# Sorted expert rows on one core: the low halves loaded by a transposing transfer instead of turned on TensorE

## The chip, the cores and the metric

The kernel runs on one core of one Trainium2 chip. The metric is the device time of one execution in microseconds; each kernel is timed in several runs and the median is given. Engines are called PE (TensorE), DVE (VectorE), ACT (ScalarE), POOL (GpSimd) and SP (SyncE), as in the profile.

## The reference

An attention-like layer and a mixture of experts over 16 x 512 = 8192 tokens of width 128:

```python
h = tanh(ln(x) @ W1.T + b1);  s = h @ w2.T + b2;  e = exp(s - max(s))
ctx = cumsum(e * ln(x)) / cumsum(e)
x = x + ln(tanh(concat(ctx, ln(x)) @ Wc.T + bc))
n = ln(x)
logits = -sum((n - keys)**2) + n @ rw.T + rb            # 16 experts
topv, topi = top_k(logits, 4);  w = softmax(topv)
hidden = gelu(n @ w1[e].T + b1[e])                      # 512 wide
fused = sum over the 4 chosen e of w * (hidden @ w2[e].T + b2[e])
x = x + ln(fused)
```

## The kernel before

The attention stage goes over the 16 batches and ends, for each token and each of its four experts, with a scatter: POOL's indirect DMA (L649) writes the token's row into `dispatch`, a table in HBM with one region per expert. A row is 144 words of 32 bits: 128 words that hold the normed token as two float16 halves of its value (`HI` and `LO`, 128 numbers each, whose sum is the number), and 16 words of expert numbers, destinations and weights. 224 of the 256 scatters come before the expert stage; 32 are spread between the sends of its first 96 tiles.

The expert stage works through 136 tiles of 256 rows (`SLOTS`), 128 with one expert each and 8 whose two halves may have different experts. For a tile n, with buffer q = n % 4 and u = q % 2:
- SP loads its 256 rows into `rows2[q]` (L557; in the last eight tiles as two halves, L597), after the tile that used the buffer before has been turned on PE and matched on DVE (L555, L556).
- PE turns the rows (`turn`, L1208): four transposes of 128x128 float16, two of the high and two of the low halves, into a PSUM bank; ACT copies them to `xT16[u]` (L927).
- PE's `up` computes the 512 hidden numbers as 12 matmuls of 256 columns (L1226 to L1228): high weights by high rows, high by low, low by high. ACT applies gelu (L919), DVE splits the result in two float16 parts (L1778, L1780), PE's `down` multiplies with the second weights in 24 matmuls (L1242 to L1246).
- DVE compares the expert numbers (`head`, L1794, L1787) and takes weights and destinations (`choice`, L1801, L1803). ACT weighs the two halves of the result into one of four result buffers (L935, twice per tile), and POOL sends them to `expert_out` by two indirect DMAs (L657). Before DVE's choice and ACT's weighing for a tile, the sends of the tile four before must have landed.

Each engine has its own written order. In a round of PE stand `turn(n+3)`, `up(n+2)`, `down(n)`; in one of DVE `head(n+2)`, the splits of n and `choice(n)`; in one of ACT the copy for n+3, gelu for n+2 and the weighing of n. The credits of the semaphores let each run ahead as far as buffers allow. During the first sixteen tiles SP also writes a blank pad for one expert between two loads (L561). After the expert stage the four results of each token are gathered, summed, normed and added.

Of the kernel before, what the change touches and what calls it, by code (L numbers as in the profile page):

```python
# [14 lines left out]
P = 128  # L15
# [27 lines left out]
HI, LO = 0, D  # L43
# [126 lines left out]
def build(nc, x, W1, b1, w2, b2, Wc, bc, keys, fw1, fb1, fw2, fb2, rw, rb, out):  # L170
# [7 lines left out]
    with ExitStack() as ctx:  # L178
# [20 lines left out]
        with ExitStack() as work:  # L199
# [139 lines left out]
            rows2 = [s1(f"rows2_{q}", [P, 2, ROW]) for q in range(GROUP)]  # L339
# [4 lines left out]
            xT16 = [s1(f"xT16_{u}", [P, 2, SLOTS], F16) for u in range(2)]  # L344
# [30 lines left out]
            psX = [bank[u][:, 0:SLOTS].bitcast(F16).rearrange("p (a s) -> p a s", a=2) for u in range(2)]  # L375
# [83 lines left out]
            rows_in = [sem(f"rows_in{q}") for q in range(GROUP)]  # L459
            turned = Signal(sem("turned"), credit=GROUP)  # L460
# [25 lines left out]
            FIRST_HALF = LAST * TURN // GROUP  # L486

# [11 lines left out]
            def loaded(eng, h, q):  # L499

                mixed = isinstance(h, int) and h >= FIRST_HALF
                eng.wait_ge(rows_in[q], FIRST_HALF * 16 + (h - FIRST_HALF + 1) * 32 if mixed else h * 16 + 16)

# [30 lines left out]
            with nc.Block() as block:  # L534
                @block.sync
                def _(sp):
# [16 lines left out]
                    def load(n, h, q):  # L553
                        sp.wait_ge(turned.sem, turned.free(n, GROUP))
                        sp.wait_ge(match_ready.sem, match_ready.free(n, GROUP))  # L555
                        at = sp.value_load(tile_tab[0:1, 1, bass.ds(n, 1)], min_val=0, max_val=E * REGION)  # L556
                        sp.dma_start(rows2[q][:], dispatch[bass.ds(at, SLOTS), :].rearrange("(h p) w -> p h w", p=P))\  # L557
                          .then_inc(rows_in[q], 16)

# [31 lines left out]
                    for k in range(TURN):  # L591
                        n, h, q = tile(LAST, k)
                        sp.wait_ge(turned.sem, turned.free(n, GROUP))
                        sp.wait_ge(match_ready.sem, match_ready.free(n, GROUP))
                        for i in range(2):
                            at = sp.value_load(half_row[0:1, 2 * k + i:2 * k + i + 1], min_val=0, max_val=E * REGION + P)
                            sp.dma_start(rows2[q][:, i, :], dispatch[bass.ds(at, P), :]).then_inc(rows_in[q], 16)  # L597
# [382 lines left out]
                def _(pe):  # L980
# [218 lines left out]
                    pe.sem_inc(up_psum.sem, up_psum.start)  # L1199
                    pe.sem_inc(down_psum.sem, down_psum.start)  # L1200

                    def turn(n, h, q):
# [684 lines left out]
```

## Time and profile before

| | us |
|---|---|
| median of 3 runs | 836.43 |
| lowest, highest | 835.75, 846.37 |
| profiled execution | 845.29 |
| its span, first to last instruction | 843.4 |
| busy: PE, DVE, ACT, POOL | 732.4, 698.5, 589.9, 560.9 |

The last row sums over stages that have different limits. The expert stage takes about half of the span, from about 332 to 785 us, and is the only one in which the edited lines run.

### The profile page before, as it was taken

The page shows a single profiled execution, that of the slowest core. Times are in us where ns is not written, and L with a number is a line of the kernel's source. Part 1 is how long each engine was busy: PE and PEld are TensorE (multiplying, and loading weights), DVE is VectorE, ACT ScalarE, POOL GpSimd, SP SyncE. Part 2 cuts the span into 40 slices and gives each one's busy share as a digit, 9 for nine tenths or more (in the row PEclk, how much of TensorE's full clock was granted, in tenths as well). Part 3 has the DMA queues.
Part 4 walks back from the last instruction along what each step waited for, and adds up shares of the span by engine and source line. Part 5 has one row for each costly group of instructions (what it writes and reads, how often), then busy time and mean ns, then how long its engine had stood idle before and what let it go on. Part 6 is the DMA issues. An engine that isn't in the chain of part 4 may idle for free.

```text
span 843.4 us, 26185 instructions
## 1 busy us (share of the span) xinstructions
PE 732.4 (87%) x6848; PEld 568.2 (67%) x6849; DVE 698.5 (83%) x2474; ACT 589.9 (70%) x1483; POOL 560.9 (67%) x562
## 2 busy tenths in 40 slices
PE   8868888888888743987999999999999999998992
PEld 6545555655655432876888888888888989977441
DVE  5566898898898857788899999898989999975687
ACT  5646466556666531876788989988888999987145
POOL 2042777777777777777677777777777777754242
PEclk9776898897998855999899999999999999999997
DMA  9920111111111112444333333333333333313994
GB/s 269 293 81 25 54 56 60 58 57 60 58 61 57 57 57 80 139 132 143 94 101 94 96 100 96 95 97 98 100 91 98 96 99 95 98 52 120 379 378 136
DMA packets 90608, 92.99 MB, mean 110 GB/s; under 512 B 12561, under 2 KB 70522, under 8 KB 90536
## 3 DMA queue, kind: packets, MB, share of 16 engines
q1 hardware_dynamic: 72800, 56.13, 22.4%
q0 software_dynamic: 17056, 35.76, 12.4%
q8 instruction: 36, 0.59, 0.3%
q14 instruction: 36, 0.29, 0.1%
q10 hardware_dynamic: 680, 0.22, 0.1%
HBM read 49.70 MB, written 43.40 MB: 110 GB/s over the span
## 4 chain that ended last, share of the span: by engine, by line
PE 48%; POOL 25%; issue 13%; DVE 7%; ACT 4%; DMA 2%; ACTq 0%; SPq 0%; DVEq 0%; POOLq 0%
POOL dispatch L649 21%; PE psU L1226 7%; PE bank L1244 6%; PE bank L1242 6%; PE psU L1228 5%; PE psU L1227 5%; PE bank L1246 5%; POOL expert_out L657 4%; PE bank L1208 3%; PE psU L1299 2%; PE bank L1299 2%; PE bank L1059 2%; DMA expert_out<-xproj,back 2%; DVE hT L1778 1%; PE bank L984 1%
## 5 line engine op out<-in xcount | busy, mean ns | idle before, releaser
L657 POOL DMA_INDIRECT expert_out<-xproj,back x272 | 284.3, 1045 | 103.2 <-issue 70.5
L649 POOL DMA_INDIRECT dispatch<-rows_all,place x256 | 255.7, 999 | 136.3 <-issue 76.2
L1226 PE MATMUL psU<-xT,W1S 128*128 128x256 f16 (+1 forms) x576 | 155.8, 271 | 4.2 <-issue 1.4
L1242 PE MATMUL bank<-W2S,hT 128*128 x1088 | 150.7, 219 | 5.6 <-DVE wctx L1780 3.7
L1228 PE MATMUL psU<-xT,W1S 128*128 128x256 f16 (+1 forms) x576 | 155.2, 270 | 0.0
L1227 PE MATMUL psU<-xT,W1S 128*128 128x256 f16 (+1 forms) x576 | 154.7, 269 | 0.0
L919 ACT ACTIVATE xn<-psU,b1T,unscale 128x256 f32<-128x256 f32 (+1 forms) x288 | 135.9, 554 | 25.8 <-PE psU L1228 12.9
L1244 PE MATMUL bank<-W2S,hT 128*128 x1088 | 152.0, 219 | 0.0
L1246 PE MATMUL bank<-W2S,wctx 128*128 x1088 | 149.7, 219 | 0.0
L919 ACT ACTIVATE xT<-psU,b1T,unscale 128x256 f32<-128x256 f32 (+1 forms) x288 | 135.8, 555 | 15.9 <-issue 7.5
L1780 DVE SCALAR_TENSOR_TENSOR wctx<-xn,scales,hT 128x512 f16<-128x512 f32 x136 | 102.2, 751 | 4.8
L1780 DVE SCALAR_TENSOR_TENSOR wctx<-xT,scales,hT 128x512 f16<-128x512 f32 x136 | 102.1, 751 | 4.8
L1242 PEld LDWEIGHTS bank<-W2S,hT 128*128 128x128 f16 x1088 | 85.9, 98 | 16.4 <-issue 9.2
L935 ACT ACTIVATE xproj<-bank,meta 128x128 f32<-128x128 f32 x272 | 86.6, 381 | 6.7 <-PE bank L1246 5.2
L1246 PEld LDWEIGHTS bank<-W2S,wctx 128*128 128x128 f16 x1088 | 83.7, 98 | 0.0
L1244 PEld LDWEIGHTS bank<-W2S,hT 128*128 128x128 f16 x1088 | 82.3, 98 | 1.9 <-issue 0.2
L1778 DVE TENSOR_SCALAR hT<-xn,scales 128x512 f16<-128x512 f32 x136 | 71.5, 526 | 12.7 <-PE bank L1246 10.5
L1226 PEld LDWEIGHTS psU<-xT,W1S 128*128 x576 | 56.1, 97 | 25.4 <-issue 10.5
L1778 DVE TENSOR_SCALAR hT<-xT,scales 128x512 f16<-128x512 f32 x136 | 67.2, 494 | 5.5 <-PE bank L1246 5.4
L927 ACT ACTIVATE xT<-bank 128x256 f32<-128x256 f32 x136 | 54.8, 403 | 23.0 <-PE bank L1208 20.3
L1208 PE MATMUL bank<-ident,rows 128*128 128x128 f16 x544 | 53.4, 221 | 17.0 <-issue 11.6
L1228 PEld LDWEIGHTS psU<-xT,W1S 128*128 x576 | 56.6, 98 | 8.0
(328 smaller groups left out, 1318.2 us busy)
## 6 DMA issues: line engine op xcount, KB each, us to landing
rows<-dispatch SPq DMA_DIRECT2D x128, 144.0 KB
W1S<-expert_out SPq DMA_DIRECT2D x6, 1024.0 KB, 14.9
expert_out<-xproj,back POOLq DMA_INDIRECT x272
W1S<-in_L_ffn_w_dram SPq DMA_DIRECT2D x8, 512.0 KB, 6.8
W2S<-in_L_ffn_w_dram SPq DMA_DIRECT2D x8, 512.0 KB, 8.5
dispatch<-rows_all,place POOLq DMA_INDIRECT x256, 2.3
W2S<-expert_out SPq DMA_DIRECT2D x4, 1024.0 KB, 14.6
out_dram<-X SPq DMA_DIRECT2D x16, 256.0 KB, 3.4
```

What stands on the lines that cost most here:

```text
L649: pool.indirect_dma_start(dispatch[:, :], bass.IndirectOffsetOnAxis(ap=place[u][:, j * K + k:j * K + k + 1], axis=0), rows[u][:, j, :], No ...
L657: pool.indirect_dma_start(expert_out[:, :], bass.IndirectOffsetOnAxis(ap=back[q][:, s:s + 1], axis=0), y[q][:, s, :], None, bounds_check=l ...
L919: ins = act.activation(act_h[u][:, cc, at], psU[u][:, cc, at], ACT.Gelu, bias=b1T[:, bass.ds(e[i] * FC + cc, 1)], scale=unscale[:, 0:1])
L935: ins = act.activation(y[q][:, s, :], psY[s][:, 0:D], ACT.Copy, scale=meta[q][:, 2 * s + 1:2 * s + 2])
L1226: pe.matmul(psU[u][:, cc, at], wh, hi, start=True, stop=False)
L1227: pe.matmul(psU[u][:, cc, at], wh, lo, start=False, stop=False)
L1228: ins = pe.matmul(psU[u][:, cc, at], wl, hi, start=False, stop=True)
L1242: pe.matmul(psY[s][:, 0:D], h_hi[u][:, cc, rows_of[s]], wh[s], start=(cc == 0), stop=False)
L1244: pe.matmul(psY[s][:, 0:D], h_hi[u][:, cc, rows_of[s]], wl[s], start=False, stop=False)
L1246: ins = pe.matmul(psY[s][:, 0:D], h_lo[u][:, cc, rows_of[s]], wh[s], start=False, stop=(cc == FC - 1))
L1778: v.tensor_scalar(h_hi[u][:, s, :], act_h[u][:, s, :], scales[:, 2:3], None, ALU.mult).then_inc(c.sem, c.step())
L1780: v.scalar_tensor_tensor(h_lo[u][:, s, :], act_h[u][:, s, :], scales[:, 2:3], h_hi[u][:, s, :], ALU.mult, ALU.subtract).then_inc(h_ready.s ...
```

## The change

The row of `dispatch` has its low halves first. `rows2` is narrower by them: the plain load brings only the high halves and the 16 words. A second transfer on SP's queue, with `transpose=True`, reads the 256 x 128 low halves from HBM and puts them, with rows and columns exchanged, into a new tile `xL16[q]` (four of them). PE turns only the high halves, two transposes per tile; the bank and ACT's copy are half as wide; `up` reads its low operand from `xL16[q]` and waits for `low_in`. A new semaphore `x_used`, raised by the first matmul of `up`, holds SP's load of tile n until tile n-3 has begun. Offsets in DVE's match move with the columns. In the last eight tiles each half has its own plain and its own transposing transfer.

```diff
-HI, LO = 0, D
+LO, HI = 0, D
+KEPT = HI // 2
...
-            rows2 = [s1(f"rows2_{q}", [P, 2, ROW]) for q in range(GROUP)]
+            rows2 = [s1(f"rows2_{q}", [P, 2, ROW - KEPT]) for q in range(GROUP)]
...
-            xT16 = [s1(f"xT16_{u}", [P, 2, SLOTS], F16) for u in range(2)]
+            xT16 = [s1(f"xT16_{u}", [P, SLOTS], F16) for u in range(2)]
+            xL16 = [s1(f"xL16_{q}", [P, SLOTS], F16) for q in range(GROUP)]
...
+            low_in = [sem(f"low_in{q}") for q in range(GROUP)]
+            x_used = Signal(sem("x_used"), credit=GROUP - 1)
...
                     def load(n, h, q):
                         sp.wait_ge(turned.sem, turned.free(n, GROUP))
+                        sp.wait_ge(x_used.sem, x_used.free(n, GROUP - 1))
                         sp.wait_ge(match_ready.sem, match_ready.free(n, GROUP))
...
-                        sp.dma_start(rows2[q][:], dispatch[bass.ds(at, SLOTS), :].rearrange("(h p) w -> p h w", p=P))\
+                        sp.dma_start(rows2[q][:], dispatch[bass.ds(at, SLOTS), KEPT:].rearrange("(h p) w -> p h w", p=P))\
                           .then_inc(rows_in[q], 16)
+                        sp.dma_start(xL16[q][:], halves_of_x[bass.ds(at, SLOTS), LO:LO + D], transpose=True).then_inc(low_in[q], 16)
...
                         loaded(pe, h, q)
                         pe.wait_ge(xT16_ready.sem, xT16_ready.free(n, 2))
-                        for part in range(2):
-                            for s in range(2):
-                                ins = pe.transpose(psX[u][:, part, s * P:(s + 1) * P], rows2h[q][:, s, part * D:(part + 1) * D],
-                                                   ident16[:])
+                        for s in range(2):
+                            ins = pe.transpose(psX[u][:, s * P:(s + 1) * P], rows2h[q][:, s, 0:D], ident16[:])
...
                         pe.wait_ge(xT16_ready.sem, xT16_ready.done(n))
+                        loaded(pe, h, q, low_in)
...
-                                hi, lo = xT16[u][:, 0, at], xT16[u][:, 1, at]
+                                hi, lo = xT16[u][:, at], xL16[q][:, at]
...
-                                pe.matmul(psU[u][:, cc, at], wh, hi, start=True, stop=False)
+                                ins = pe.matmul(psU[u][:, cc, at], wh, hi, start=True, stop=False)
+                                if cc == 0 and i == 0:
+                                    ins.then_inc(x_used.sem, 1)
```

On SP, in the loop over the tiles of one expert, the loads of two tiles stand like this before (L557 is the load, `rows_0` stands for `rows2` of q = 0):

```order
332 L556 ISA [waits match_ready,turned]
333 L556 TENSOR_LOAD tile_tab
334 L556 ISA x2
335 L557 ISA
336 L557 DMA rows_0<-dispatch 128x2x144
337 L554 REGISTER_ALU
338 L556 ISA [waits match_ready,turned]
339 L556 TENSOR_LOAD tile_tab
340 L556 ISA x2
341 L557 ISA
342 L557 DMA rows_1<-dispatch 128x2x144
```

and like this now, for one tile (`xL_2` is `xL16` of q = 2):

```order
461 L561 REGISTER_ALU
462 L564 ISA [waits match_ready,x_used,turned]
463 L564 TENSOR_LOAD tile_tab
464 L564 ISA x2
465 L565 ISA
466 L565 DMA rows_2<-dispatch 128x2x80
467 L567 ISA
468 L567 DMA_TRANSPOSE xL_2<-dispatch 128x256
```

Between a tile's plain load and the next tile's wait stand an address instruction and the transposing issue, and the wait has one more semaphore.

On PE, where one tile is turned and the `up` of the tile before it begins, the order before is:

```order
681 L1208 MATMUL bank<-ident,rows_1 128x128 [waits xT16_ready,rows_in1]
682 L1208 MATMUL bank<-ident,rows_1 128x128 x3
683 L1217 REGISTER_ALU
684 L1221 ISA [waits xT16_ready]
685 L1226 ISA [waits gelu_ready]
686 L1226 MATMUL psU<-xT_0,W1S 128x256
687 L1227 MATMUL psU<-xT_0,W1S 128x256
```

and now:

```order
681 L1220 MATMUL bank<-ident,rows_1 128x128 [waits xT16_ready,rows_in1]
682 L1220 MATMUL bank<-ident,rows_1 128x128
683 L1228 REGISTER_ALU
684 L1233 ISA [waits low_in0,xT16_ready]
685 L1238 ISA [waits gelu_ready]
686 L1238 MATMUL psU<-xT_0,W1S 128x256
687 L1241 MATMUL psU<-xL_0,W1S 128x256
```

Two transposes are gone, the wait ahead of `up` takes in `low_in`, and the second matmul reads `xL`.

## Rows read from the trace of the kernel before

**Rows 1.** The page's first part: busy us, share of the span, instructions.

```profile
PE 732.4 (87%) x6848; PEld 568.2 (67%) x6849; DVE 698.5 (83%) x2474; ACT 589.9 (70%) x1483; POOL 560.9 (67%) x562
```

**Rows 2.** Busy time by stretch: us, each engine's busy us, PE clock, DMA share, GB/s.

```profile
400.00:697.00 297.00, 287.70 (x3813) 256.63 (x3814) 270.11 (x664) 261.80 (x666) 227.56 (x218) 0.99 0.33 97
697.00:742.00 45.00, 44.89 (x616) 41.64 (x614) 42.66 (x113) 41.80 (x108) 32.67 (x32) 1.00 0.34 95
742.00:785.00 43.00, 39.76 (x445) 31.48 (x444) 25.45 (x67) 30.19 (x90) 22.49 (x22) 1.00 0.37 120
```

**Rows 3.** POOL in order of time: start, length, idle before and what ended it.

```profile
602.60 1.17 POOL L649 DMA_INDIRECT dispatch<-rows_all,place  x1 [0.30 <-issue]
...
606.66 0.98 POOL L657 DMA_INDIRECT expert_out<-xproj,back  x1 [0.30 <-issue]
...
659.22 1.16 POOL L657 DMA_INDIRECT expert_out<-xproj,back  x1 [0.30 <-issue]
...
692.25 0.98 POOL L657 DMA_INDIRECT expert_out<-xproj,back  x1 [0.31 <-issue]
...
709.64 0.98 POOL L657 DMA_INDIRECT expert_out<-xproj,back  x1 [0.38 <-issue]
```

**Rows 4.** ACT in order of time: the weighed results of tiles 79, 96, 112, 114, 124.

```profile
599.52 0.64 ACT L935 ACTIVATE xproj<-bank,meta 128x128 f32<-128x128 f32 x2
...
654.48 0.63 ACT L935 ACTIVATE xproj<-bank,meta 128x128 f32<-128x128 f32 x2
...
702.48 0.64 ACT L935 ACTIVATE xproj<-bank,meta 128x128 f32<-128x128 f32 x2
...
708.21 0.64 ACT L935 ACTIVATE xproj<-bank,meta 128x128 f32<-128x128 f32 x2
...
737.10 0.64 ACT L935 ACTIVATE xproj<-bank,meta 128x128 f32<-128x128 f32 x2
```

**Rows 5.** Who waited for whom, 355 to 697 us: total, times, longest.

```profile
POOL expert_out L657 <- issue: 55.9, 182, 0.5
...
DVE meta L1801 <- DMA expert_out<-xproj,back: 13.7, 12, 4.1
```

**Rows 6.** PE in order of time, where a tile is turned.

```profile
716.46 0.39 PE L1208 MATMUL bank<-ident,rows 128*128 128x128 f16 x4
716.69 0.27 PE L1226 MATMUL psU<-xT,W1S 128*128 128x256 f16 x1
```

**Rows 7.** DVE in order of time: two matches that follow each other.

```profile
706.57 0.23 DVE L1794 SCALAR_TENSOR_TENSOR match<-rows,tile_e 128x16 f32<-128x16 f32 x1
...
709.42 0.24 DVE L1794 SCALAR_TENSOR_TENSOR match<-rows,tile_e 128x16 f32<-128x16 f32 x1
```

**Rows 8.** ACT's copy of the turned rows: ns shortest/median/longest.

```profile
L927 ACT ACTIVATE xT<-bank x136: 383/409/488, 335.7 to 767.1; 128x256 f32<-128x256 f32 x136
```

**Rows 9.** SP's queue: three first issues; loads and pads (ns shortest/median/longest).

```profile
332.50 3.03 SPq L557 DMA_DIRECT2D rows<-dispatch  x3
...
L557 SPq DMA_DIRECT2D rows<-dispatch x128: 352/378/402, 332.5 to 725.0; - x128
...
L561 SPq DMA_DIRECT2D dispatch<-blank x17: 395/396/1602, 345.6 to 403.5; - x17
```

**Rows 10.** The chain that ended last: a load's flight, start and length.

```profile
333.88 2.31 DMA rows<-dispatch
```

**Rows 11.** DMA queues, 400 to 700 us: packets, MB, share of 16 engines.

```profile
q1 hardware_dynamic: 26121, 14.17, 18.1%
```

**Rows 12.** PE in order of time: its longest wait in the expert stage.

```profile
401.05 0.61 PE L1208 MATMUL bank<-ident,rows 128*128 128x128 f16 x4 [5.75 <-issue]
```

More of the change, by code:

```diff
@@ L374, in build @@
             psN = bank[3]
-            psX = [bank[u][:, 0:SLOTS].bitcast(F16).rearrange("p (a s) -> p a s", a=2) for u in range(2)]
+            psX = [bank[u][:, 0:SLOTS // 2].bitcast(F16) for u in range(2)]
             psY = [bank[2 + s] for s in range(2)]
@@ L486, in build @@
             FIRST_HALF = LAST * TURN // GROUP
+            halves_of_x = dispatch[:, :].bitcast(F16)
             table = psZ[:].rearrange("p t d -> p (t d)")[:, 0:512].rearrange("p (a n) -> p a n", a=2)
@@ L497, in tile, with loaded @@
                 return t * TURN + k, t * (TURN // GROUP) + k // GROUP, k % GROUP
-            def loaded(eng, h, q):
+            def loaded(eng, h, q, part=None):
                 mixed = isinstance(h, int) and h >= FIRST_HALF
-                eng.wait_ge(rows_in[q], FIRST_HALF * 16 + (h - FIRST_HALF + 1) * 32 if mixed else h * 16 + 16)
+                eng.wait_ge((part or rows_in)[q], FIRST_HALF * 16 + (h - FIRST_HALF + 1) * 32 if mixed else h * 16 + 16)
             def tile2(t, k):
@@ L593, in _ @@
                         sp.wait_ge(turned.sem, turned.free(n, GROUP))
+                        sp.wait_ge(x_used.sem, x_used.free(n, GROUP - 1))
                         sp.wait_ge(match_ready.sem, match_ready.free(n, GROUP))
@@ L596, in _ @@
                             at = sp.value_load(half_row[0:1, 2 * k + i:2 * k + i + 1], min_val=0, max_val=E * REGION + P)
-                            sp.dma_start(rows2[q][:, i, :], dispatch[bass.ds(at, P), :]).then_inc(rows_in[q], 16)
+                            sp.dma_start(rows2[q][:, i, :], dispatch[bass.ds(at, P), KEPT:]).then_inc(rows_in[q], 16)
+                            sp.dma_start(xL16[q][:, i * P:(i + 1) * P], halves_of_x[bass.ds(at, P), LO:LO + D], transpose=True)\
+                              .then_inc(low_in[q], 16)
                     sp.wait_ge(groups_set, 1)
@@ L1199, in _ @@
                     pe.sem_inc(up_psum.sem, up_psum.start)
+                    pe.sem_inc(x_used.sem, x_used.start)
                     pe.sem_inc(down_psum.sem, down_psum.start)
@@ L1786, in head_by_halves @@
                         for i in range(2):
-                            ins = v.scalar_tensor_tensor(match[q][:, i, :], rows2[q][:, i, EXPERT:DEST], half_e[:, 2 * k + i:2 * k + i + 1],
-                                                         rows2[q][:, i, DEST:ROW], ALU.is_equal, ALU.mult)
+                            ins = v.scalar_tensor_tensor(match[q][:, i, :], rows2[q][:, i, EXPERT - KEPT:DEST - KEPT], half_e[:, 2 * k + i:2 * k + i + 1],
+                                                         rows2[q][:, i, DEST - KEPT:], ALU.is_equal, ALU.mult)
                         ins.then_inc(match_ready.sem, 1)
@@ L1793, in head @@
                         loaded(v, h, q)
-                        v.scalar_tensor_tensor(match[q][:], rows2[q][:, :, EXPERT:DEST], tile_e[:, bass.ds(n, 1)],
-                                               rows2[q][:, :, DEST:ROW], ALU.is_equal, ALU.mult).then_inc(match_ready.sem, 1)
+                        v.scalar_tensor_tensor(match[q][:], rows2[q][:, :, EXPERT - KEPT:DEST - KEPT], tile_e[:, bass.ds(n, 1)],
+                                               rows2[q][:, :, DEST - KEPT:], ALU.is_equal, ALU.mult).then_inc(match_ready.sem, 1)
                     def choice(n, h, q, c):
```

## The prediction

> **What bounds the kernel now.** The profiled execution took 845.29 us, of which 843.4 are span and 1.9 lie outside it. The change touches only the expert stage, from about 332 us to 785 us, so the page's totals [rows 1] only say that four engines are all well filled. I then cut that stage into three stretches [rows 2]: 400 to 697 us, 697 to 742 us and 742 to 785 us.
>
> In the first stretch PE is busy for 287.70 of 297 us, which looks like a PE bound, but the chain of waits says otherwise. POOL's sends have nothing ahead of them but the 0.30 us that stand before each of its instructions: 182 such gaps, 55.9 us in all [rows 5], and the timeline shows one after the other at that distance [rows 3]. To see who leads I counted tiles: L935 runs twice for a tile and L657 twice, so the 79th tile (counted from 0) has its result at 599.52 + 0.64 = 600.2 [rows 4] and is sent at 606.66 [rows 3]. POOL is 6.5 us, two tiles, behind its suppliers there. They in turn are held by it: VectorE waits 13.7 us for returned rows before L1801 [rows 5], as there are four result buffers. So POOL sets the pace of tiles up to 95: from tile 79 to tile 96 its sends advance 52.56 us, 3.09 us per tile (two sends each and every third tile one of the 32 scatters left over).
>
> After tile 95 POOL has sends only: 659.22 to 692.25 for 12 tiles, 2.75 us per tile [rows 3]. PE's side is slower than that, 654.48 to 702.48 for 16 tiles, 3.00 us [rows 4], so the backlog melts: the result of tile 96 waited 4.1 us, that of tile 114 (708.85 to 709.64) 0.8 us. From 697 us PE's side leads, at (737.10 - 702.48) / 12 = 2.885 us per tile. PE is busy for 44.89 of 45 us there, VectorE for 42.66 and ScalarE for 41.80 [rows 2]. In the last eight tiles, which mix two experts, PE is busy for 39.76 of 43 us while VectorE has 25.45 [rows 2].
>
> **Removed: two of four transposes per tile on PE.** The four L1208 start at 716.46 and the first L1226 behind them at 716.69 [rows 6]: 0.23 us for four, so 0.115 us for two. Over 136 tiles that is 15.6 us of PE time, the most that the removal can bring. What it brings by stretch:
> - tiles 0 to 95: POOL's sends and scatters are untouched. What PE saves makes the results wait longer. 0 us. The 5.75 us gap at 401.05 [rows 12], in which PE waited for nothing that the profile shows, also stays.
> - tiles 96 to 111: PE's side goes from 3.00 to 2.885 us, still above POOL's 2.75, so all of it counts: 16 x 0.115 = 1.8 us.
> - tiles 112 to 125: PE would go from 2.885 to 2.77. But VectorE's own round, L1794 to L1794, is 706.57 to 709.42, 2.85 us [rows 7], and none of the eight instructions between is marked as having waited. It ends next, so only 14 x 0.035 = 0.5 us come through.
> - the last ten tiles: VectorE has room, PE leads, about 8 x 0.115 = 0.9 us (the last two tiles are given by the drain).
>
> Sum: 3.2 us.
>
> **Halved: ScalarE's copy.** L927 takes 0.409 us for 128x256 [rows 8]; half the columns save between 0 and 0.2 us. ScalarE has 3 us of idle in 45 where PE leads [rows 2] and isn't late anywhere, so I count 0. VectorE's matches read the same columns of a narrower tile: 0.
>
> **Added: one transposing transfer per tile on SP's queue** (two in each of the last eight tiles). The trace has none, so I bound it. On SP, a plain load costs 1.33 us from one issue to the next when nothing holds it (three issues in 3.03 us, less the last one's 0.38, by two [rows 9]). The transposing issue comes on top, with some 0.07 us for its address. The nearest row is the plain issue itself, 0.378 us; the longest DMA issue on this queue, a pad's, took 1.602 us [rows 9]; if SP were held until the data had landed it would be 2.31 us [rows 10]. I take 0.4 to 0.5, as it is one instruction of the same kind and only 64 KB: SP then needs 1.9 us per tile against 2.85. What hides it is SP's idle time. That cover is gone when the issue reaches 2.85 - 1.33 - 0.07 = 1.45 us where PE leads, or 3.09 - 1.40 = 1.7 us where POOL does.
>
> The bytes hardly change: 576 B per row before, 320 + 256 after. Packets go from 272 per load to about 528 on q1. q1's 26121 packets took 18.1% of 16 engines in 300 us, 33 ns each [rows 11], so 256 more are 8.5 engine-us, 0.53 us spread over 16, per 2.9 us. The engines are a third busy [rows 2]; they would be about a half. From below the packets, smaller than before, add nothing; from above, at four times the price, they add 2.1 us to the load's 0.57 and just fit in 2.85.
>
> The Trainium skill, page "VectorE: DVE Perf Modes", section "The three transpose paths", has a DMA transpose of 128x128 in 16 bits at 1309 ns against 390 ns on TensorE, and its rules advise TensorE wherever PSUM is an acceptable destination. By it 256 rows would be an estimated 2.6 us, and if SP or the queue were held for that long, the sum would be that of the slower rival below. No row of this trace shows such a transfer; of TensorE's side the trace says less than the page, 0.23 us for four.
>
> **Added: waits.** SP's load of tile n now also waits for x_used, the first matmul of tile n-3, which shortens the lead. Before, the release was the match of tile n-4: that of tile 117 ends at 706.80 [rows 7] and tile 121 is transposed at 716.46 [rows 6], 9.7 us later. Now, in PE rounds of 2.88 us: the matmul that starts at 716.69 ends at 716.96, and the transposes that need the load it releases come two rounds after those at 716.46, at 722.2, 5.2 us later. SP needs 0.9 us to its issue's end and the data 2.31 us [rows 10], so 2.0 us remain of what were 6.5. Queued behind that wait on SP are only later loads, the pads and, at the end, the gathers. PE's new wait for low_in before tile n's up matmuls comes three rounds after the release, at 725.3; with the transposing issue 0.5 us after the plain one, the turned half may take 6.8 us to land before PE stands. During the first sixteen tiles SP writes a pad between loads; there an SP round gets near 3.1 us, but the results have some 5 us of backlog in front of POOL. I count 0 for all of these.
>
> **Forecast.** 845.3 - 3.2 = 842.1 for a profiled execution. Against the median of the runs, 836.43, the same step gives 833.2; I predict 833 us.
>
> **Rivals.**
> 1. SP or its queue is held by the transposing transfer (slower). One mechanism: the issue, or the queue's time per transfer, is over about 1.5 us, and SP becomes the pace setter. For it speak that it is a different instruction, that the smallest unit is a row of 256 B scattered over 128 partitions, and the 1.602 us of a pad's issue. Against it: SP has 1.5 us of idle per tile. The price: at 1.6 us a round is 3.0 and only the mixed tiles, with two loads of 3.0 against 4.4 us, lose: 8 x 1.6 = 13 us, 846 to 849. At 2.31 us a round is 3.71 us against a mean of 3.15 (347.0 to 740.6 for tiles 0 to 125): 126 x 0.56 + 8 x 3.0 = 95 us, 931. I put this rival at 890. The page's 1309 ns belongs here.
> 2. PE leads everywhere in the timed runs. The profiled execution took 8.9 us more than the median; if that is POOL's, POOL leads less when nothing is recorded, and PE's 15.6 us come through: 821. Against it: 6.5 us of backlog at tile 79, and VectorE's 2.85.
> 3. Nothing, or a small loss: the shorter lead or fuller DMA engines delay a few loads or the returned rows by some us, which eats the 3 us: 836 to 842. The load that lands latest has only 2.0 us in hand.
> A larger backlog carried past tile 95 could add 2 to 5 us to the saving; that, down to 827, is in the forecast's own spread.
>
> **How the numbers follow.** Forecast with its spread, 827 to 835: 0.60. Rival 3: 0.17. Rival 2: 0.08. Rival 1: 0.15. The range takes in all but rival 1's larger prices: 821 to 848. Faster or slower by 2% is 16.7 us, about what this measurement can tell from no change. Faster by more would need rival 2 and something on top: 0.04. Slower by more is rival 1 beyond its lowest price: 0.14. The rest, 0.82, is within.
>
> **What would show it.** Right: POOL still at 0.30 us gaps up to about tile 96; two L1220 per tile; rounds of about 2.85 us past 700 us with VectorE nearly gapless; the transposing issue on SP under 0.6 us, and no wait of PE for a transfer. Wrong: SP's issues back to back with the transposing one over 1.5 us, PE waiting for DMA at its transposes or at the first up matmul, POOL with gaps before tile 95.

## The result, and the profile after

| | before | changed |
|---|---|---|
| median of 4 runs, us | 841.4 | 850.93 |
| lowest, highest | 835.75, 847.48 | 850.33, 853.99 |
| profiled execution, its span | 845.29, 843.4 | 851.39, 849.6 |

The ratio is 1.0130, 95% interval 1.0076 to 1.0184: slower by 1.3%, clear of the noise though less than 2%, and outside the predicted range of 821 to 848 us. A repetition in another comparison gave 850.88 against 839.25 us, 1.0146 [1.0086, 1.0206]. Ratios, here and below, leave disturbed slow runs out, so they can differ a little from the ratio of medians.

The page of the changed kernel, first part (busy us, share, instructions) and the line of q1, against [rows 1, 11]:

```profile
PE 719.0 (85%) x6576; PEld 551.3 (65%) x6577; DVE 702.5 (83%) x2474; ACT 575.4 (68%) x1483; POOL 559.9 (66%) x562
...
q1 hardware_dynamic: 112224, 56.15, 24.8%
```

PE lost 13.4 us of work in 272 transposes and ACT 14.5 us, and the kernel became slower. The stretches, columns as in [rows 2]: the first two as there; then the last ten tiles, from the result of tile 125 to that of tile 135 (counted from 0); and two five-microsecond pieces of these:

```profile
400.00:697.00 297.00, 279.62 (x3607) 243.22 (x3606) 272.16 (x662) 250.13 (x665) 224.30 (x215) 1.00 0.38 98
697.00:742.00 45.00, 40.44 (x534) 36.79 (x534) 40.36 (x106) 37.85 (x102) 32.66 (x31) 1.00 0.40 88
...
738.54:788.14 49.60, 39.76 (x447) 34.21 (x448) 26.69 (x69) 30.60 (x93) 20.40 (x19) 0.86 0.32 91
...
740.00:745.00 5.00, 3.20 (x30) 2.88 (x31) 2.91 (x8) 1.40 (x5) 1.93 (x2) 0.71 0.16 37
765.00:770.00 5.00, 5.00 (x54) 5.00 (x53) 2.03 (x7) 3.69 (x11) 0.00 (x0) 0.56 0.20 44
```

The same last ten tiles in the kernel before:

```profile
739.95:781.86 41.91, 38.67 (x459) 31.55 (x458) 27.04 (x72) 30.86 (x92) 21.61 (x20) 1.00 0.32 100
```

In the first two stretches PE's saving turned into idle time. In the last ten tiles PE is busy for longer with fewer instructions (39.76 us for 447 against 38.67 us for 459), and its granted clock is 0.86 instead of 1.00; in two pieces it is 0.56 to 0.71, towards the lower of its levels, 1.2 of 2.4 GHz. Just before the slow matmuls of those pieces PE had stood still for data, 2.77 us up to 741.16 and 2.02 us up to 762.87 (rows below).

To find where the time went I measured, in each trace, the time from one weighed result on ACT to another. Each number is the difference of two ACT rows like those in [rows 4]; results of tiles 125 and 135 of the changed kernel, then of the kernel before:

```profile
738.54 0.64 ACT L947 ACTIVATE xproj<-bank,meta 128x128 f32<-128x128 f32 x2
...
788.14 0.62 ACT L947 ACTIVATE xproj<-bank,meta 128x128 f32<-128x128 f32 x2 [2.30 <-PE bank L1260]
```

```profile
739.95 0.64 ACT L935 ACTIVATE xproj<-bank,meta 128x128 f32<-128x128 f32 x2
...
781.86 0.63 ACT L935 ACTIVATE xproj<-bank,meta 128x128 f32<-128x128 f32 x2 [2.23 <-PE bank L1246]
```

49.6 us against 41.9 us for the last ten. All stretches (e9 and e10 are second profiles of the two kernels; backlog is how long the result of tile 15 stood ready before POOL sent it):

| us for tiles | 0-8 | 8-21 | 21-56 | 56-95 | 95-125 | 125-135 | backlog |
|---|---|---|---|---|---|---|---|
| before | 27.0 | 48.1 | 106.7 | 122.0 | 89.8 | 41.9 | 6.1 |
| e9, before again | 27.7 | 48.1 | 106.7 | 122.0 | 89.7 | 42.0 | 5.9 |
| changed | 26.7 | 51.0 | 108.5 | 120.6 | 91.2 | 49.6 | 0.8 |
| e10, changed again | 27.9 | 49.8 | 108.8 | 120.3 | 91.1 | 48.2 | 0.8 |
| e1, two turns | 28.0 | 41.6 | 109.7 | 122.7 | 90.7 | 42.2 | 6.2 |
| e2, extra transfer | 28.4 | 46.9 | 105.8 | 123.4 | 89.8 | 45.7 | 2.0 |
| e3, eight buffers | 26.2 | 50.6 | 108.6 | 120.2 | 90.1 | 45.8 | 0.7 |
| e4, none in mixed tiles | 26.3 | 48.7 | 109.0 | 120.2 | 90.2 | 42.0 | 2.5 |
| e5, pads spaced | 25.1 | 43.2 | 108.6 | 120.3 | 91.7 | 47.5 | 2.2 |
| e7, e5 and mixed as before | 26.7 | 42.2 | 109.4 | 121.3 | 89.9 | 41.9 | 6.0 |
| e11, lead alone | 28.0 | 40.0 | 109.0 | 121.7 | 91.5 | 42.6 | 5.7 |

The loss has two places: +4.4 us up to tile 56, where SP also writes pads, and +7.7 us in the last ten tiles, eight of which are mixed. The first is larger than it looks: both traces of the kernel before hold the 5.75 us gap of [rows 12], the changed kernel's do not. Against the traces of e1 (179.3 us up to tile 56) and e11 (177.0), which have no gap either, its 186.2 us are 7 to 9 us more. Between tiles 56 and 125 it is 211.8 us in both kernels: 69 tiles with the transposing transfer lose nothing, and gain nothing either. The first tile's result comes between 341 and 353 us in these traces, whatever the kernel, so spans differ by more than the stage does.

SP's issues in the changed kernel (ns shortest/median/longest, first and last start), the plain load, the transposing one, and the transposing one of the mixed tiles:

```profile
L565 SPq DMA_DIRECT2D rows<-dispatch x128: 372/387/899, 326.1 to 728.3; - x128
...
L567 SPq DMA_TRANSPOSE xL<-dispatch x128: 1120/1127/2384, 326.6 to 728.8; - x128
...
L608 SPq DMA_TRANSPOSE xL<-dispatch x16: 1115/1117/2302, 731.5 to 770.7; - x16
```

The transposing issue holds SP for 1.127 us, three times the plain one, and for as long at 128x128 (1.117) as at 256x128. SP in order of time, first where pads stand between the loads, then in the mixed tiles:

```profile
357.63 0.38 SPq L565 DMA_DIRECT2D rows<-dispatch  x1
358.13 1.13 SPq L567 DMA_TRANSPOSE xL<-dispatch  x1
360.00 0.41 SPq L570 DMA_DIRECT2D dispatch<-blank  x1
361.26 0.37 SPq L565 DMA_DIRECT2D rows<-dispatch  x1
...
744.08 0.35 SPq L607 DMA_DIRECT2D rows<-dispatch  x1
744.57 1.12 SPq L608 DMA_TRANSPOSE xL<-dispatch  x1
746.53 0.35 SPq L607 DMA_DIRECT2D rows<-dispatch  x1
```

With a pad a round of SP is 361.26 - 357.63 = 3.63 us, more than the 3.09 us per tile that POOL needs; in the mixed tiles a load is 746.53 - 744.08 = 2.45 us and a tile needs two, 4.9 us, against 42/10 = 4.2 to 4.4 us of the others. SP runs back to back in both. What that does downstream, POOL in the first place, then DVE and PE in the second:

```profile
396.88 1.15 POOL L669 DMA_INDIRECT expert_out<-xproj,back  x1 [1.22 <-ACT xproj L947]
...
401.04 1.10 POOL L669 DMA_INDIRECT expert_out<-xproj,back  x1 [1.72 <-ACT xproj L947]
...
741.14 0.36 DVE L1801 SCALAR_TENSOR_TENSOR match<-rows,half_e 128x8 f32<-128x8 f32 x2 [2.87 <-DMA rows<-dispatch]
...
741.16 0.28 PE L1220 MATMUL bank<-ident,rows 128*128 128x128 f16 x2 [2.77 <-DMA rows<-dispatch]
...
762.87 0.40 PE L1220 MATMUL bank<-ident,rows 128*128 128x128 f16 x2 [2.02 <-DMA rows<-dispatch]
```

POOL's backlog is gone (0.8 us at tile 15) and it waits for ACT. In the kernel before it does so by more than a few tenths only once up to tile 56, behind PE's gap at 401.05, a row that the prediction's account of POOL left out:

```profile
407.74 1.13 POOL L657 DMA_INDIRECT expert_out<-xproj,back  x1 [3.21 <-ACT xproj L935]
```

In the mixed tiles both PE and DVE wait for the plain rows. PE turns a tile's plain rows before it needs the turned half, and the plain transfer stands behind the previous transposing issue on SP.

### The profile page after: what moved, and what is told of

Its sections match the earlier page's. It is cut to its first block, busy times and chain, and to the rows that moved or that the text cites. A ratio compares the mean times of both kernels' runs of the same rounds, so it can differ in the third digit from the quotient of the medians.

```text
span 849.6 us, 26047 instructions
## 1 busy us (share of the span) xinstructions
PE 719.0 (85%) x6576; PEld 551.3 (65%) x6577; DVE 702.5 (83%) x2474; ACT 575.4 (68%) x1483; POOL 559.9 (66%) x562
## 3 DMA queue, kind: packets, MB, share of 16 engines
q1 hardware_dynamic: 112224, 56.15, 24.8%
q0 software_dynamic: 17056, 35.76, 12.4%
## 4 chain that ended last, share of the span: by engine, by line
PE 54%; DVE 20%; SPq 8%; issue 8%; ACT 6%; DMA 2%; DVEq 0%; ACTq 0%; POOLq 0%
PE psU L1238 7%; PE bank L1258 6%; PE bank L1256 6%; PE psU L1242 5%; PE psU L1241 5%; PE bank L1260 5%; PE bank L1071 3%; PE bank L1096 2%; SPq L567 2%; PE psU L1313 2%; PE bank L1313 2%; DVE outs L1458 2%; PE bank L1220 2%; SPq L608 2%; ACT outs L805 2%
## 5 line engine op out<-in xcount | busy, mean ns | idle before, releaser
L1238 PE MATMUL psU<-xT,W1S 128*128 128x256 f16 (+1 forms) x576 | 157.5, 274 | 16.2 <-issue 7.2
L1242 PE MATMUL psU<-xT,W1S 128*128 128x256 f16 (+1 forms) x576 | 156.9, 273 | 0.0
L1241 PE MATMUL psU<-xL,W1S 128*128 128x256 f16 (+1 forms) x576 | 156.6, 273 | 0.0
L1256 PEld LDWEIGHTS bank<-W2S,hT 128*128 128x128 f16 x1088 | 87.0, 99 | 11.7 <-issue 4.8
L1238 PEld LDWEIGHTS psU<-xT,W1S 128*128 x576 | 56.9, 99 | 45.2 <-issue 32.9
L1258 PEld LDWEIGHTS bank<-W2S,hT 128*128 128x128 f16 x1088 | 83.7, 99 | 1.8 <-issue 0.2
L1242 PEld LDWEIGHTS psU<-xT,W1S 128*128 x576 | 57.7, 100 | 7.2
L1220 PE MATMUL bank<-ident,rows 128*128 128x128 f16 x272 | 38.1, 222 | 25.8 <-DMA rows<-dispatch 19.1
L1241 PEld LDWEIGHTS psU<-xL,W1S 128*128 x576 | 58.0, 101 | 2.6
## 6 DMA issues: line engine op xcount, KB each, us to landing
W1S<-expert_out SPq DMA_DIRECT2D x6, 1024.0 KB, 14.5
```

The costliest lines, as they stand in the source:

```text
L1238: ins = pe.matmul(psU[u][:, cc, at], wh, hi, start=True, stop=False)
L1241: pe.matmul(psU[u][:, cc, at], wh, lo, start=False, stop=False)
L1242: ins = pe.matmul(psU[u][:, cc, at], wl, hi, start=False, stop=True)
L1256: pe.matmul(psY[s][:, 0:D], h_hi[u][:, cc, rows_of[s]], wh[s], start=(cc == 0), stop=False)
L1258: pe.matmul(psY[s][:, 0:D], h_hi[u][:, cc, rows_of[s]], wl[s], start=False, stop=False)
```

## The experiments

The medians of before in the three comparisons were 840.7 (e1 to e4), 839.28 (e5 to e8) and 839.25 us (e9 to e12).

**e1: the removal alone.** The kernel before, with two transposes and half a copy. The low operand is the high halves again, so the correction by the low halves is left out of the result:

```diff
-                        for part in range(2):
-                            for s in range(2):
+                        for s in range(2):
...
-                                hi, lo = xT16[u][:, 0, at], xT16[u][:, 1, at]
+                                hi, lo = xT16[u][:, 0, at], xT16[u][:, 0, at]
```

> The kernel before, with PE turning only the high halves and ScalarE copying only them; the low operand of the first layer reads the high halves instead, so the correction term is wrong and the output with it. No transfer and no wait is changed. Theory A (the removal is worth what the prediction said, and the loss lies in the transfer): 1 to 6 us faster than before, and in the profile a round past 700 us of 2.83 to 2.87 us. Rival B (with two transposes fewer PE's sequencer no longer gets its register work and waits done behind them, so an idle gap of about 0.3 us opens before the first matmul of a tile and eats the saving): within 1 us of before, round 2.88 to 3.0 us, PE waiting more than 15 us for nothing but issue before that matmul.

Measured: 840.3 us, 1.0003 [0.9967, 1.0039]. The removal brings nothing that the runs can tell, also where PE led: the interval is -2.8 to +3.3 us, and the forecast saving of 3.2 us lies just outside it. Tiles 95 to 125 take 90.7 us against 89.8. ACT's results of tiles 116 to 120 in e1:

```profile
713.68 0.64 ACT L935 ACTIVATE xproj<-bank,meta 128x128 f32<-128x128 f32 x2
716.43 0.64 ACT L935 ACTIVATE xproj<-bank,meta 128x128 f32<-128x128 f32 x2
719.19 0.64 ACT L935 ACTIVATE xproj<-bank,meta 128x128 f32<-128x128 f32 x2
721.92 0.63 ACT L935 ACTIVATE xproj<-bank,meta 128x128 f32<-128x128 f32 x2
725.43 0.64 ACT L935 ACTIVATE xproj<-bank,meta 128x128 f32<-128x128 f32 x2
```

Three rounds are 2.75 us, shorter than the 2.885 of before, and the fourth is 3.51: here the saving comes and is lost again. The engines' fourth rounds are those that also read the next four expert numbers. The removal is not shown to be what makes them long: e11, with all four transposes, has a round of 706.27 - 702.66 = 3.61 us from tile 115 to 116, where e1 has 3.56, and the changed kernel's fourth rounds past tile 112 are 3.0 us. In the waits, PE's pause ahead of a tile's first `up` matmul, 400 to 690 us, in the kernel before, in e1 and in the changed kernel:

```profile
PEld psU L1226 <- issue: 5.2, 24, 0.2
```

```profile
PEld psU L1224 <- issue: 12.4, 47, 0.3
```

```profile
PEld psU L1238 <- issue: 21.2, 70, 0.5
```

The gap grows by 7.2 us in e1 and by 16 us in the changed kernel, which has one semaphore more there. A reading that fits is that the issue of the wait and register instructions behind the transposes (order rows 683 to 685 above) is less covered by two transposes than by four. How much of it is on the path was not separated.

**e2: the transfer alone.** The kernel before, whose SP also issues transposing transfers into two tiles that nobody reads, each after the one two tiles earlier has landed (the trace lists no such wait on SP):

```diff
+                        sp.dma_start(xL16[q][:], halves_of_x[bass.ds(at, SLOTS), LO:LO + D], transpose=True).then_inc(low_in[q], 16)
```

> The kernel before, with all four transposes and full loads, and the transposing transfers of the low halves added behind each load, into two buffers that nobody reads; SP waits for the one two tiles before, so that two writes never meet. Theory A (SP is held 1.13 us by each transposing issue and this only binds in the last eight tiles, with two of them per tile, and beside the pads): 6 to 12 us slower than before, of which 4 to 8 in the last ten tiles, middle stretch unchanged at POOL's pace. Rival B (the loss is in the lead that x_used takes away): within 2 us of before.

Measured: 850.22 us, 1.0088 [1.0046, 1.0130]. The transfer alone, with PE's work and the long lead as before, makes most of the loss. Its profile shows 3.8 us of it in the last ten tiles. Up to tile 56 it takes 181.1 us, about as much as before, but without the gap that both traces of before have: against e1 and e11 it loses 2 to 4 us there, and the backlog is 2.0 us instead of about 6. So both places show here as well.

**e3: the lead restored.** The changed kernel with eight `xL16` buffers, so that `x_used` holds no load:

```diff
-            x_used = Signal(sem("x_used"), credit=GROUP - 1)
+            x_used = Signal(sem("x_used"), credit=TURN - 1)
```

> The changed kernel with eight buffers for the turned low halves instead of four, so that x_used holds a load only until tile n-7 has begun, which is always past: the lead of the kernel before is back, the transfers stay. Theory A (SP's time per load binds, not the lead): within 3 us of the changed kernel, that is 8 to 12 us slower than before, the last ten tiles as slow as in the changed kernel. Rival B (the lead is the loss): back to before or 1 to 4 us faster than before, and PE and VectorE wait under 5 us in all for loaded rows.

Measured: 850.02 us, 1.0097 [1.0055, 1.0139]. In the traces the last ten tiles go from 49.6 (48.2 in e10) to 45.8 us, as in e2; nothing else moves. In the timed runs it is 0.9 us less than the changed kernel, which is not told from nothing. The waits from 725 to 790 us in the changed kernel and in e3:

```profile
DVE match L1801 <- DMA rows<-dispatch: 13.3, 7, 3.5
```

```profile
DVE match L1808 <- DMA rows<-dispatch: 11.1, 6, 2.6
```

Even with the lead of before, SP's 4.9 us per tile leave DVE without rows. The last ten tiles in e10, then in e3:

```profile
740.85:789.10 48.25, 39.53 (x447) 32.93 (x448) 26.50 (x69) 30.64 (x93) 20.38 (x19) 0.93 0.35 102
```

```profile
741.87:787.68 45.81, 39.30 (x445) 30.90 (x446) 27.38 (x73) 30.57 (x93) 21.45 (x20) 1.00 0.36 105
```

PE's clock stays at 1.00 in e3, against 0.93 and 0.86 with the short lead. About 3.8 us of the loss of these tiles is SP's pace alone; another 2.4 to 3.8 us is there when the lead is short as well, and then with a lower clock.

**e4: the mixed tiles without it.** The changed kernel; the last eight tiles issue no transposing transfer and PE does not wait for one there (their low operand is stale):

```diff
-                            sp.dma_start(xL16[q][:, i * P:(i + 1) * P], halves_of_x[bass.ds(at, P), LO:LO + D], transpose=True)\
-                              .then_inc(low_in[q], 16)
```

> The changed kernel without the transposing transfers of the last eight tiles; their low operand is what was left in the buffer, so the output of these tiles lacks its right correction term. Theory A: the last ten tiles take the 42 us of the kernel before or a little less instead of 50, so it is 7 to 9 us faster than the changed kernel and 2 to 5 us slower than before. Rival B (the loss is spread over the 128 other tiles): no more than 3 us faster than the changed kernel.

Measured: 845.42 us, 1.0046 [1.0011, 1.0080]; tiles 125 to 135 take 42.0 us. Sixteen issues hold about half of the loss: 5.5 us between the medians of the changed kernel and e4. 4.7 us above before remain, elsewhere.

**e5: the pads spaced.** The changed kernel, a pad after every second load:

```diff
-                    for e in range(E):
-                        load(*tile(1 + e // TURN, e % TURN))
-                        pad(sp.value_load(pad_at[0:1, e:e + 1], min_val=e * REGION, max_val=e * REGION + TOKENS))
...
+                    for i in range(2 * E):
+                        load(*tile(1 + i // TURN, i % TURN))
+                        if i % 2:
+                            e = i // 2
+                            pad(sp.value_load(pad_at[0:1, e:e + 1], min_val=e * REGION, max_val=e * REGION + TOKENS))
```

> The changed kernel with the sixteen pads on SP's queue after every second load instead of every load. Theory A (between tile 8 and 21 an SP round of load, transposing issue and pad, some 3.6 us, is longer than a tile and uses up the backlog before POOL): the stretch from tile 8 to 21 goes from 51 us back to 48 or less and POOL still has 4 us or more of backlog at tile 15; the whole kernel is 2 to 4 us faster than the changed one. Rival B (the early loss comes from the shorter lead or from PE's own gaps): nothing moves by more than 1 us.

Measured: 845.92 us, 1.0059 [1.0023, 1.0095], 5.0 us below the changed kernel. Tiles 0 to 56 take 176.9 us instead of 186.2, as long as in e11; the backlog at tile 15 is 2.2 us, less than the 4 that were expected. SP's round with a pad in two is in the trace of e5:

```profile
365.71 0.38 SPq L565 DMA_DIRECT2D rows<-dispatch  x1
366.22 1.13 SPq L567 DMA_TRANSPOSE xL<-dispatch  x1
368.18 0.39 SPq L565 DMA_DIRECT2D rows<-dispatch  x1
...
372.00 0.37 SPq L565 DMA_DIRECT2D rows<-dispatch  x1
```

2.47 us without a pad and 372.00 - 368.18 = 3.82 with one, a mean of 3.15, about POOL's pace.

**e6: one transfer turns both halves.** No transposes on PE and no copy on ACT, and the plain load brings only the 16 words; the transposing issue is 256x256:

```diff
-                        sp.dma_start(xL16[q][:], halves_of_x[bass.ds(at, SLOTS), LO:LO + D], transpose=True).then_inc(low_in[q], 16)
+                        sp.dma_start(xL16[q][:], halves_of_x[bass.ds(at, SLOTS), 0:2 * D], transpose=True).then_inc(low_in[q], 16)
```

> The changed kernel with both halves turned by one transposing transfer per tile (256 rows x 256 columns), no transposes on PE and no copy on ScalarE; the plain load brings only the 16 words. Theory A (the transposing issue has a fixed price on SP, 1.12 us at 128 and at 256 rows): the issue stays between 1.1 and 1.3 us; PE saves another 0.115 us per tile, but POOL and then VectorE set the pace, so tiles 56 to 125 take the same 212 us within 3; the last ten tiles take 46 to 52 us; the whole is 6 to 14 us slower than before. Rival B (the issue is paid per block of 16 x 128, and was hidden at 256 rows by chance): the issue is over 2 us and the kernel over 50 us slower. Rival C (PE's side was the limit and the gap before the first matmul of a tile vanishes with the turn): 3 us or more faster than before.

Measured: 851.38 us, 1.0122 [1.0073, 1.0171], no different from the changed kernel. The issue in e6:

```profile
L565 SPq DMA_TRANSPOSE xL<-dispatch x128: 1207/1217/2572, 337.7 to 737.2; - x128
```

Twice the data costs SP 0.09 us more. Taking the other two transposes off PE too brings no gain. It does not price them by itself, as PE now also waits for these transfers to land, 13.0 us in all between 400 and 790 us.

**e7: both places cured.** e5, and the mixed tiles loaded and turned as before:

```diff
-                            sp.dma_start(rows2[q][:, i, :], dispatch[bass.ds(at, P), KEPT:]).then_inc(rows_in[q], 16)
-                            sp.dma_start(xL16[q][:, i * P:(i + 1) * P], halves_of_x[bass.ds(at, P), LO:LO + D], transpose=True)\
-                              .then_inc(low_in[q], 16)
+                            sp.dma_start(rows2f[q][:, i, :], dispatch[bass.ds(at, P), :]).then_inc(rows_in[q], 16)
```

> The changed kernel with its last eight tiles loaded and turned as in the kernel before (whole rows, four transposes, ScalarE copies the low half into the buffer) and with the pads after every second load. Theory A (all of the loss lies in the eight mixed tiles, about 8 us, and beside the pads, about 3 us): within 2 us of before; tiles 0 to 135 take 433 to 438 us, the last ten 42 to 43. Rival B (a loss of several us is left in the 128 other tiles by the shorter lead): 3 us or more slower than before.

Measured: 839.3 us, 0.9992 [0.9960, 1.0023]. The two cures together take back the whole loss: from the changed kernel 5.0 us by the pads (e5) and 6.6 us by the mixed tiles (e5 to e7), 11.6 together, which is what e10 is above before. How it is shared is less sure, as each of these differences is known to some 3 us; e4 gives 5.5 for the mixed tiles, or 4.8 to 6.9 when each kernel is set against the runs of before beside it. 128 transposing transfers are left in e7 and cost nothing that can be told. Nor do they bring anything: tiles 0 to 135 take 431.4 us in e7, against 435.5 in before with its gap, and 434.9 in e1 and 432.8 in e11 without it.

**e8: one more wait on PE.** The kernel before:

```diff
                         pe.wait_ge(xT16_ready.sem, xT16_ready.done(n))
+                        loaded(pe, h, q)
```

> The kernel before with one wait more per tile: ahead of a tile's first matmul PE waits once more for its rows, which have long been there. Theory A (part of the new gap before that matmul is the sequencer's time for the low_in wait): PE waits for issue alone before the first matmul of a tile in 10 to 20 us in all between 400 and 690 us, against 5.2 us before, each gap under 0.3 us; the time stays within 1.5 us of before, as POOL and VectorE set the pace. Rival B (the gap came from the transfer's landing or from having fewer transposes alone): this sum stays under 7 us.

Measured: 887.48 us, 1.0486 [1.0412, 1.0561] (its runs lie between 874.54 and 889.59, and the profile is of the slowest). The wait is always met, and I had not expected anything of this size. PE in e8:

```profile
459.14 0.61 PE L1208 MATMUL bank<-ident,rows 128*128 128x128 f16 x4 [5.70 <-issue]
```

The gap of [rows 12] comes six times, at 401.24, 459.14, 516.85, 574.73, 632.56 and 690.45 us, once in each pass of PE's loop over 16 tiles. It is not the whole price. Five gaps more are 28.5 us, and the kernel is about 41 us slower. Behind each gap PE also starts at the lower clock, 0.50 for the first 3 us:

```profile
459.00:462.00 3.00, 2.86 (x15) 1.98 (x16) 0.00 (x0) 0.83 (x2) 0.00 (x0) 0.50 0.10 26
```

The pages' rows on the queue that brings instructions (packets, MB, share), of e8, of before and of the changed kernel:

```profile
q8 instruction: 82, 1.34, 0.7%
```

```profile
q8 instruction: 36, 0.59, 0.3%
```

```profile
q8 instruction: 27, 0.44, 0.2%
```

**e12: e8 with a shorter loop.** PE's loop body is 8 tiles instead of 16:

```diff
-                    with pe.Fori(0, PASSES) as t:
-                        for i in range(2):
-                            turns_of_tiles(t, i)
...
+                    with pe.Fori(0, LAST - 1) as t:
+                        for k in range(TURN):
...
```

> The kernel before with the extra wait ahead of each tile's first matmul (as in e8_one_more_wait), but with PE's loop written over 8 tiles per pass instead of 16. Theory A (the 5.7 us gap at each pass of that kernel is the fetching of a loop body that had grown too long, not the wait): no such gap is left, and the time is within 4 us of before. Rival B (the wait itself stalls PE once per 16 tiles): the gaps of 5.7 us stay, now in every second pass, and the kernel is 40 us slower than before.

Measured: 841.69 us, 1.0015 [0.9979, 1.0052], 21 packets on q8 and none of the six gaps. So e8's loss comes with the length of the loop body, not with waiting. Each gap goes with about 9 more packets of 16.3 KB: (82 - 36) / 5 for the five gaps more than before, and 36 - 27 for the one that the changed kernel doesn't have. In e8 they are spread over the whole pass; q8 from 402 to 459.5 us:

```profile
q8 instruction: 9, 0.15, 1.2%
```

In the kernel before, q8 brings nothing from 450 to 690 us, while PE goes through the same loop. So some 147 KB of instructions are brought again in a pass, from the jump back on, where the body has grown too long. The Trainium skill, page "Runtime: NRT & Kernel Launch", section "Instruction fetch mechanics", gives PE room for 128 KiB of instructions, filled in blocks of 16 KiB, and says that a taken branch whose target isn't in the current window of two pages forces a fetch before execution goes on. The size of the packets agrees, and nine of them per pass fit an estimate of a body near the 128 KiB. A window of two pages does not agree: the passes of before from 450 us on jump back over a body of more than two such blocks and fetch nothing. The price of the stall, 5.6 to 5.8 us, is from the rows above.

e12 also answers what e8 was made for. PE's pause ahead of a tile's first `up` matmul, 400 to 690 us, with one wait more than before (5.2):

```profile
PEld psU L1227 <- issue: 11.0, 40, 0.4
```

It grows by about 6 us and the kernel's time does not.

**e9 and e10: the two kernels again.**

> The kernel before, unchanged, for a second profile and more times. Theory A: the 5.7 us gap of PE at the end of the first pass of its 16-tile loop, seen in the first trace of before and in none of the kernels with the same or a shorter loop of PE since, comes or goes from run to run; tiles 8 to 21 take 42 us without it or 48 with it, the other stretches stay within 2 us of the first trace. Rival B: it belongs to this program and is there again.

Measured: 840.46 us, 0.9996 [0.9963, 1.0029]. The gap is there again, at the same place:

```profile
401.39 0.60 PE L1208 MATMUL bank<-ident,rows 128*128 128x128 f16 x4 [5.78 <-issue]
```

> The changed kernel, unchanged. It should be slower than before by 1.0 to 1.5%, lose 7 to 10 us between tiles 8 and 21 against a trace of before without the gap, 7 to 8 us in the last ten tiles, and nothing over 2 us elsewhere in the expert stage. If the loss sits elsewhere in this second trace, the stretches of the first were chance.

Measured: 850.88 us, 1.0146 [1.0086, 1.0206]; no such gap, and the stretches of the first profile within 1.4 us. Tiles 8 to 21 take 8 to 10 us more than in e1 and e11, which have no gap either, as was expected.

**e11: the shorter lead alone.** The kernel before with `x_used`:

```diff
                         sp.wait_ge(turned.sem, turned.free(n, GROUP))
+                        sp.wait_ge(x_used.sem, x_used.free(n, GROUP - 1))
```

> The kernel before with the x_used wait alone: SP's load of tile n waits for the first matmul of tile n-3; all transposes and loads as before. Theory A (the shorter lead costs nothing unless SP is slow too): within 1.5 us of before, no wait of PE for loaded rows after tile 21, last ten tiles 42 us. Rival B (the lead by itself is what cost 4 us in the mixed tiles of the changed kernel): last ten tiles 44 us or more.

Measured: 840.35 us, 1.0011 [0.9977, 1.0046]. The new wait costs nothing that can be told by itself (the interval is -1.9 to +3.9 us); the last ten tiles take 42.6 us. In the traces it costs only together with a slow SP (e3).

## Why the prediction was wrong, step by step

**The transposing issue: the step that failed.** I took 0.4 to 0.5 us, "as it is one instruction of the same kind and only 64 KB", and put its cost to the kernel at 0. It is 1.127 us, and beside the pads and the double loads it cost the kernel its whole loss, some 10 us. My bounds (0.378 to 2.31) held it; I chose by the nearest row instead of asking what a different instruction might do. The Trainium skill, page "VectorE: DVE Perf Modes", section "The three transpose paths", has 1309 ns for a DMA transpose of 128x128. SP was held for 1.117 us at 128x128, nearer to that than my value. The estimate of 2.6 us for 256 rows that I made from it did not come: 1.127 at 256x128 and 1.217 at 256x256 (e6) say that the price is nearly all per instruction.

The Trainium skill, page "Advanced Engine Details and Errata", section "X-Bar Transpose (TRN2)", has transposing DMAs as fast as regular ones. For moving the data that agrees roughly, since the engines' share went from 0.33 to 0.38 only; for the issue it does not, 1.127 against 0.387 us, and here the measurement decides.

**The cover.** "That cover is gone when the issue reaches 1.45 us where PE leads, or 1.7 where POOL does" was right for tiles with one load and nothing else: 1.127 is below it, and tiles 56 to 125 lost nothing (e7 shows the same for the timed runs). It was wrong as a threshold for the kernel, as I never worked it out for the places with more on SP:
- The pads. I had SP's round "near 3.1 us" already and counted the 5 us of backlog as cover. With 2.45 us for the two transfers the round is 3.63 us; over sixteen pads that is about 16 x 0.54 = 8.6 us, more than the 6.1 us of backlog. Measured 5.0 us (e5).
- The mixed tiles, two loads each. The threshold is there half of 4.4 us less 1.40, 0.8 us and not 1.45. My rival put 1.6 us as the lowest price at which they lose, 13 us; at 1.12 they lost 5 to 7 us (e4, e7).

So the slower rival's mechanism was the one that happened, at a price between the forecast's and its own, and I had no case for a middle price. Of my signs of being wrong two came, PE waiting for rows at its transposes and POOL with gaps before tile 95; the third, an issue over 1.5 us, did not. 833.2 plus 5.0 plus 6.6 is 844.8, within my range; the rest is the next step and the median, which was 836.43 in the three runs I had and 839 to 841 in all later comparisons.

**The removal, 3.2 us.** "0 us for tiles 0 to 95" was right (e1, e7). The 2.3 us for tiles 96 to 125 did not come: 91.2 against 89.8 us, and 90.7 with nothing changed but the removal (e1). ACT's results of tiles 96, 112 and 124 in the changed kernel, beside that of tile 125 above (738.54) and against [rows 4], show three parts:

```profile
651.38 0.64 ACT L947 ACTIVATE xproj<-bank,meta 128x128 f32<-128x128 f32 x2
...
700.40 0.64 ACT L947 ACTIVATE xproj<-bank,meta 128x128 f32<-128x128 f32 x2
...
734.49 0.64 ACT L947 ACTIVATE xproj<-bank,meta 128x128 f32<-128x128 f32 x2
```

Tiles 96 to 112 take 49.0 us instead of 48.0, where I had 1.8 us of saving; every fourth round is 3.4 to 3.6 us long there, against 3.2 to 3.4 before, and the cause stays open. Tiles 112 to 124 take 34.1 us instead of 34.6, and 33.9 in e7: there the small saving came as forecast. The round to tile 125, 738.54 - 734.49 = 4.05 us instead of 2.85, already has a wait for rows of the mixed tiles in it, 0.95 us on PE at 735.27. Nor did the 0.9 us of the last tiles come: with all cured they take 41.9 us (e7).

**VectorE as the next bound, 2.85 us per tile.** Right as a pace: tiles 112 to 124 take (734.49 - 700.40) / 12 = 2.84 us each, and the round of VectorE shown here, in which nothing is marked as having waited, is 709.22 - 706.38 = 2.84 us. Six instructions stand between two matches, not the eight that the prediction counted. That VectorE holds every one of these rounds is not shown, as PE is busy for 33.75 of the 34.09 us.

```profile
706.38 0.23 DVE L1808 SCALAR_TENSOR_TENSOR match<-rows,tile_e 128x16 f32<-128x16 f32 x1
...
709.22 0.23 DVE L1808 SCALAR_TENSOR_TENSOR match<-rows,tile_e 128x16 f32<-128x16 f32 x1
```

**ACT's copy, 0.** Right in effect. Its median is 0.303 us now, against 0.409 [rows 8], and e1 moved nothing.

**The shorter lead, 0.** Right alone (e11). Beside the long issue it was wrong in the traces, where 2.4 to 3.8 us of the mixed tiles' loss went when the lead was restored (e3); the timed runs of e3 do not show it.

**The wait for `low_in`, 0.** No wait for a landing of `xL` is among the larger ones; but the instruction itself adds to PE's issue gap (21.2 against 12.4 us in e1, and 11.0 in e12 against 5.2), at no cost that the runs can tell (e12).

**The 5.75 us gap "also stays".** Wrong: it is absent in the changed kernel and in all others but before and e8. Tiles 8 to 21 are faster without it (40.0 to 43.2 us in e1, e5, e7 and e11, against 48.1), and in both traces of before POOL waits 3.2 us behind it. But the timed runs of e1, e7 and e11 are those of before, so I can't say that it is worth anything; whether it comes in the runs that are not profiled is not known. Why the kernel before has it at the first jump back only stays open. (e8 has the same 640 matmuls per pass as before and one wait per tile more; the changed kernel has that wait too, but 32 matmuls less.)

**Packets.** q1's packets went from 72800 to 112224 and its share of the span from 22.4% to 24.8%. The engines were not the limit, as forecast; I had expected about a half and got 0.38.

## What to carry to other kernels

An instruction that moves work to a queue is priced per instruction and place: write down the round of the issuing engine everywhere it runs (prologue with extra writes, tail with two loads per tile), and compare each with the pace there, before calling its idle time cover. Where an operation is not in the trace, let the forecast have a case in the middle of the bounds too. Taking work off an engine that has 97% busy time brings nothing as long as another sets the pace, and a saving of 0.1 us per round is smaller than what these runs can tell.

## What the runs showed of the hardware

- A transposing DMA issued by SP holds it for 1.117 us (128x128, 16 bits), 1.127 (256x128) and 1.217 us (256x256), medians, a plain one for 0.387 us. Some transposing ones took up to 2.57 us.
- PE's loop of 16 tiles met one more wait instruction per tile and lost 5.6 to 5.8 us in each of six passes, with 82 instead of 36 packets of instructions; at 8 tiles per pass the loss was gone. Behind each of these gaps PE's granted clock was 0.50 for about 3 us. One instruction per tile was 4.9% of the kernel.
- In the mixed tiles of the changed kernel PE waited 2.77 us for rows, and its granted clock in a stretch after such waits was 0.56, against 1.00 in these tiles before. The last ten tiles took 49.6, 48.2 and 45.8 us at a clock of 0.86, 0.93 and 1.00 (the changed kernel, e10, e3). So part of such a wait can be paid a second time in slower matmuls; how much of the 6.6 us that is was not measured by itself.
